# The rounded copy of the turned maxima, on ScalarE instead of VectorE

## The edit

The copy is issued by ScalarE in place of VectorE, with the same two waits, the same source, destination and count. In ScalarE's list it stands behind the exponent of pass m and ahead of the copy of the products of m-1; in VectorE's list its places are dropped. Layer 1's attention keeps its copy on VectorE.

```diff
+        def act_MB(act, m):
+
+            wait(act, s_mt, m + 1)
+            wait(act, s_e, m - 1)
+            nc.scalar.copy(mb[m % 2][:], psT[:, 0:P]).then_inc(s_mb, 1)
...
                 dve_M(dve, 0)
-                dve_MB(dve, 0)
                 for m in range(M):
...
-                    if ahead(m + 1):
-                        dve_MB(dve, m + 1)
...
                             dve_M(dve, 8)
-                            dve_MB(dve, 8)
...
                 act_Q(act, 0)
+                act_MB(act, 0)
                 for m in range(M):
...
                     act_X(act, m)
...
                     if not L1 and m == 5:
                         act_O(act, 0)
+                    if ahead(m + 1):
+                        act_MB(act, m + 1)
                     if m > 0 and s > 0:
                         act_OT(act, m - 1)
...
                             act_K(act, 3)
+                            act_MB(act, 8)
```

## The program it belongs to

```python
q = (x @ Wq).reshape(b, n, 32, 8)
k, v = jnp.split(ctx @ Wkv, 2, axis=-1)        # 32 heads of 8
q = apply_axial_rope(q, pos_map)
k = apply_axial_rope(k, ctx_pos_map)
logits = jnp.einsum('bqhd,bkhd->bhqk', q, k) * scale
w = jax.nn.softmax(logits, axis=-1)
attn = jnp.einsum('bhqk,bkhd->bqhd', w, v)
attn = attn.reshape(b, n, 256)
return attn @ Wout + bout
...
x = x + L2_xattn(layernorm(x), ctx_1024, fside, fside, ...)
x = x + L2_ffn(layernorm(x), ...)              # int8 quantized, 256 to 256
x = x + L3_xattn(layernorm(x), ctx_1024, fside, fside, ...)
```

## The kernel as it stood

| | |
|---|---|
| median of 3 runs | 329.27 us |
| the profiled execution | 330.51 us, span 328.7 us |
| PE busy | 300.8 us, 91% |
| VectorE (DVE) busy | 236.0 us, 72% |
| ScalarE (ACT) busy | 179.7 us, 55% |
| GpSimd (POOL) busy | 178.4 us, 54% |
| from 214 to 280 us: PE, DVE, ACT, POOL busy | 60.04, 48.68, 30.18, 37.13 of 66 us |
| granted TensorE clock from 214 to 280 us | 1.00 |
| cores | 326.0 to 328.7 us |

### One profiled run, no edit

How to read it: one execution, slowest core, us unless ns; L and a number is a source line. 1 busy time by engine, 2 the same in 40 slices (tenths; PEclk the granted TensorE clock), 3 DMA queues, 4 the chain that set the end, 5 groups by cost and what they waited for, 6 DMA issues and landing times. The chain is left out here.

```text
span 328.7 us, 7049 instructions; the slowest of 8 cores (326.0 to 328.7 us)
## 1 busy us (share of the span) xinstructions
PE 300.8 (91%) x2415; PEld 242.6 (74%) x2431; DVE 236.0 (72%) x536; ACT 179.7 (55%) x436; POOL 178.4 (54%) x186
## 2 busy tenths in 40 slices
PE   6898999999999988889999999889989899899993
PEld 2467889988689756748999997456664566499993
DVE  3558777764579697676579773576678767489995
ACT  1557877774456577726676753146432355275640
POOL 1099916090274599821243895979535650116881
PEclk9799999999999999999999999999999999999999
DMA  7668621647000085009344100740000000253000
GB/s 175 237 218 236 151 67 26 263 97 201 0 3 0 1 237 212 3 3 304 159 146 144 51 1 2 241 193 2 2 1 2 2 0 2 81 210 98 0 2 32
DMA packets 12380, 31.25 MB, mean 95 GB/s; under 512 B 4149, under 2 KB 7993, under 8 KB 10426
## 3 DMA queue, kind: packets, MB, share of 16 engines
q1 hardware_dynamic: 12058, 29.37, 28.0%
q0 software_dynamic: 288, 1.44, 1.4%
HBM read 30.54 MB, written 0.26 MB: 94 GB/s over the span
## 5 line engine op out<-in xcount | busy, mean ns | idle before, releaser
L129 DVE TENSOR_TENSOR moe_wl<-moe_raw,moe_wh 128x768 fp32r<-128x768 f32 x35 | 34.6, 992 | 3.6 <-ACT moe_wh L121 3.6
L121 ACT CAST moe_wh<-moe_raw 128x768 fp32r<-128x768 f32 x45 | 37.2, 833 | 0.0
L1580 ACT ACTIVATE L_pT<-L_psE 128x1024 f32<-128x1024 f32 x20 | 20.5, 1023 | 25.5 <-PE L_psE L1544 25.5
L3204 POOL TENSOR_TENSOR L1moe_hl<-L1moe_hf,L1moe_hh 128x256 fp32r<-128x256 f32 x22 | 20.0, 921 | 25.1 <-ACT L1moe_hh L3244 22.5
L1559 DVE TENSOR_REDUCE L_mxp<-L_psS 128x8 f32<-128x1024 f32 (+2 forms) x24 | 24.7, 1042 | 7.7 <-PE L_psS L1530 7.5
L544 POOL TENSOR_TENSOR moe_wl<-moe_raw,moe_wh 128x1024 fp32r<-128x1024 f32 x9 | 21.5, 2387 | 10.8 <-ACT moe_wh L534 10.2
L129 POOL TENSOR_TENSOR moe_wl<-moe_raw,moe_wh 128x768 fp32r<-128x768 f32 x12 | 22.6, 1886 | 2.5 <-DVE L3moe_hl L2489 2.2
L534 POOL CAST moe_wh<-moe_raw 128x1024 fp32r<-128x1024 f32 x9 | 11.6, 1293 | 17.9 <-PE l_psY L701 17.9
L3043 PE MATMUL L1moe_psGU<-L1in_xh,moe_wh 128*128 128x256 f32 x88 | 18.2, 288 | 0.8 <-issue 0.6
L3129 DVE TENSOR_TENSOR L1moe_hf<-L1moe_sg,L1moe_psGU 128x256 f32<-128x256 f32 x22 | 9.1, 420 | 11.9 <-PE L1moe_psGU L3043 7.3
L3043 PE MATMUL L1moe_psGU<-L1in_xh,moe_wl 128*128 128x256 f32 x88 | 17.6, 281 | 0.0
(11 more groups left out here) (502 smaller groups left out, 1045.7 us busy)
## 6 DMA issues: line engine op xcount, KB each, us to landing
moe_raw<-in_L_pack SPq DMA_DIRECT2D x14, 1152.0 KB, 8.7
moe_raw<-in_L_attn SPq DMA_DIRECT2D x12, 512.0 KB, 7.1
moe_raw<-in_L_pack SPq DMA_DIRECT2D x2, 768.0 KB, 5.1
L1moe_spread<-in_c_gate_spread POOLq DMA_DIRECT2D x1, 1152.0 KB, 11.6
moe_raw<-in_L_pack SPq DMA_DIRECT2D x1, 384.0 KB, 3.3
x<-in_x SPq DMA_DIRECT2D x1, 256.0 KB, 3.3
w_L1q<-in_L_xattn_Wq SPq DMA_DIRECT2D x1, 256.0 KB
w_L1d<-in_L_xattn_Wkv_dca SPq DMA_DIRECT2D x1, 256.0 KB
```

What stands on the lines that cost most here:

```text
L121: copy(self.c.wh[:, s], self.c.raw[:, s]).then_inc(self.s_hi, 1)
L129: ops.tensor_tensor(self.c.wl[:, s], self.c.raw[:, s], self.c.wh[:, s].bitcast(F32), ALU.subtract).then_inc(self.s_lo, 1)
L1580: nc.scalar.activation(pT[m % 2][:], psE[:], ACT.Exp, scale=SCALE).then_inc(s_ex, 1)
L3204: nc.gpsimd.tensor_tensor(hl[u % SETS][:], hf[u % HF][:], hh[u % SETS][:].bitcast(F32), ALU.subtract).then_inc(s_hl, 1)
```

## Timing with the edit

Slower: a run takes 0.66% more time than it did.

The changed kernel takes 332.03 us, the median of 9 runs (329.70 to 332.98), against 329.58 us for the kernel before (median of 9). The ratio is 1.0066, with a 95% interval of 1.0045 to 1.0087: slower by about 2.2 us. The forecast was 329.0 us with a range to 330.4, so the measured time lies outside it and on the other side.

The account below looks back on a forecast made before the run. TensorE, busy 60.04 of the 66 us from 214 to 280, was taken to set the pace. Gains of 1.6 us less costs of 1.3 us gave about 0.3 us faster: 329.0 us, range 327.6 to 330.4.

Parts of the forecast that it names:

- most copies end before they are needed: Attention of layers 2 and 3: in most steps the copy ends before the scores, so its new engine alone moves nothing.
- the late shift: At 255.49 the copy came late and TensorE sat 0.46 us before the shift; about 0.5 us gained.
- the quantizing chain: At 237.74 the copy's 0.29 us stood ahead of this chain, on which TensorE waits; about 0.3 us gained.
- the late maxima: At 218.81 the maxima come late; about 0.25 us gained.
- the queries would be rotated 0.6 us sooner: From 259.08 VectorE could begin query work behind the copy; TensorE's 0.57 us wait at 261.48 counted as 0.6 us gained.
- ScalarE's new order: Where a new item begins, value products wait for a copy-out about 0.5 us later; twice, 1.0 us lost.
- the casts of layer 3's weights: Delayed ring casts of 0.84 us on ScalarE push a few exponents back; about 0.2 us lost.
- the query copy behind the turn at 263: The query copy, standing behind the turn at 263 us, costs perhaps 0.1 us.
- The named way to the slower side: ScalarE holds the exponent behind a cast in four or five steps more, stalling 0.5 us; time 331.0 us.

Follow-up runs that it names:

- the second set: The unaltered changed kernel measured again beside the kernel before, on the chip where the latter took 329.69 us: 333.01 us, ratio 1.0071.
- the last experiment: The unaltered changed kernel measured once more against the kernel before: 333.01 us (median of 10), ratio 1.0071.

## Afterwards

### Why the prediction was wrong

The main cause: moving the rounded copy to ScalarE put the copy of the fourth item's queries behind it in ScalarE's list. The rounded copy waits for the turn of the maxima, and so the queries waited too: they were copied 1.95 us after the start of their turn, where it had been 0.48 us. TensorE idled 1.12 us before the scores of pass 11, and right after this gap its granted clock fell from 1.00 to 0.50, from 2.4 to 1.2 GHz, on three of eight cores in one profile and five of eight in another, for 3 to 10 us. Such a core ends the attention stretch 1.2 to 3.9 us behind one without the fall, and the time is that of the slowest of eight. Three more kernels were run on another chip, each against the kernel before there. With the gap filled by five matmuls into an unused bank and the wait left as it was, the ratio was 1.0004 and no core fell, against 1.0066 and 1.0071 for the changed kernel where the kernel before took 329.58 and 329.69 us. With the gap alone put into the kernel before, where VectorE still made the copies, the ratio was 1.0111 and six cores fell. With the query copy put ahead of the rounded copy, it was 0.9963, without gap or fall.

Point by point:

- **That most copies end before they are needed, and a change of engine alone moves nothing there.** Right. A copy took 0.27 us on ScalarE against 0.29, and passes 5, 6, 8 and 13 start with no new difference over the pass before them.
- **That VectorE, freed of the copy, would gain 0.5 us at the late shift, 0.3 at the quantizing chain and 0.25 at the late maxima.** Right in kind; measured 0.73, 0.19 and 0.41 us.
- **That the queries would be rotated 0.6 us sooner.** VectorE did begin sooner and the wait of 0.57 us before their turn was gone. Alone this was worth 0.48 us: with the query copy put first, the lead over the kernel before grew from 0.88 to 1.36 us. In the changed kernel it was lost in the next step.
- **That ScalarE's new order costs 0.5 us at each of two changes of item.** Right: 0.52 and 0.50 us. With the copy-out put ahead of the rounded copy both were gone.
- **That the casts of layer 3's weights, delayed in ScalarE's list, cost 0.2 us.** They cost nothing at the end of the stretch; passes 14 and 15 even won 0.1 us back.
- **That "the query copy behind the turn at 263 costs perhaps 0.1 us".** This is the step that failed. The place and the mechanism had been named, but the sum was not made: the turn of the maxima must end, then the rounded copy, the copy-out, the query copy of 0.39 us and its low part of 0.42 us follow in a row, and the scores wait for the last. It cost 1.19 us (pass 11 starts 0.17 us ahead of the kernel before, and 1.36 us ahead without it). With 1.19 in the place of 0.1 the forecast sum would have been about 0.8 us slower instead of 0.3 faster; the order of work alone measured 0.23 us slower.
- **That a wait costs its own length.** Nothing in the forecast let a gap of TensorE cost more than the gap. That was the larger miss: 0.2 us of the loss is order of work, and about 2 us of the 2.2 us is the clock (the difference of 1.0066 and 1.0004, two ratios that are each known to about 0.0020). On the chip of the second set the same comes out: the two of ten executions in which no core fell far took 329.89 and 330.27 us, against 329.69 us before, and the other eight 331.99 to 333.55 us. With 1.19 us for the query copy the forecast would have been about 330.1 us, still inside the range of 327.6 to 330.4; it is the clock that took the time out of it. The Trainium skill, page "TensorE: Matmul & The Clock Gate", section "HAM oscillation — how this bites in real kernels", says that idle of TensorE between bursts of matmuls puts its clock back to half rate. The traces agree in kind, with 0.50 after the gap and 1.00 before it; but the waits of its example last several us, and here 1.12 us was enough on some cores. The range was too narrow for want of this.
- **The named way to the slower side**, stalls of 0.5 us in four or five passes more and 331.0 us, did not happen: the stall came at the two changes of item alone. The result ended on that side for another reason.

What stays open is which cores fall and for how long. The gap was alike on all eight (1.12 to 1.13 us where it was read), and still some had no fall, some one of about 3 us and some one of about 10.

### What to carry to other kernels

When an instruction that waits is put into an engine's list, go through everything that stands behind it there and add up the chain from the end of its wait to the first thing that the busiest engine needs; do this above all for the rare items that stand in a single pass. An idle stretch of about 1 us on TensorE is to be priced not only by its length but by what the clock may do after it, on the worst of all cores. The test is cheap: fill the gap with matmuls that write nothing of use and leave the wait as it is, and the two costs come apart.

### What the runs showed of the hardware

- A gap of 1.12 us, with two short waits of TensorE shortly ahead of it (0.58 and 0.39 us, in the kernel before with the late query copy), was followed by a fall to 0.50 on six of eight cores; with only the 0.39 us ahead, on three and five of eight; a gap of 0.95 us on one of eight. The kernel before, whose longest wait listed for TensorE's matmuls between 250 and 275 us is 0.58 us, had none there, and none after its wait of 0.78 us near 281 us. These are five profiles, so the shares are rough.
- The length of a fall is not fixed: a little over 3 us on core 1 of the first profile of the changed kernel (worked out from 0.66 and 0.50 in two neighbouring stretches of 2 us), about 10 us on four cores of the second.
- Such falls are not confined to this place. In the profile of the kernel before, cores 0 and 4 had 0.51 and 0.50 in a stretch of 2 us between 10 and 14 us; they reached the attention stretch 2 to 3 us behind the other six and ended at 328.7 us, against 326.0 to 326.5 us. That their delay is all due to the fall was not tested.
- With the gap filled the matmuls of the next pass kept their speed (0.49 us, as before the gap) although they began at the same point of the schedule.
- On one chip the clock stood at 0.81 for long stretches of layer 3's experts. The Trainium skill, page "TensorE: Matmul & The Clock Gate", section "Seeing it yourself", describes a peak-current limiter that takes the clock of a whole die to 13/16 of full speed when at least three of its cores run dense matmuls, and 13/16 is 0.81. The traces agree in the figure, on all eight cores in that stage; other spells at 0.81, as that at 60 to 68 us with the query copy put first, took in two cores only, which is not the whole die. The kernel before took 333.49 us there and 329.69 us where the last experiment ran; how much of that is this clock was not measured.
